# One token's table rows fetched by the sync engine instead of GpSimd

**Profile.** One profiled execution on the slowest core, in us unless ns is written; L12 is line 12 of the kernel. 1 busy time (PEld: TensorE's weight loads), 2 busy tenths in 40 slices (PEclk: granted clock), 3 DMA queues, 4 the chain that ended last, 5 costly groups with the idle time before them and its releaser, 6 DMA issues.

```text
span 8179.8 us, 143521 instructions
## 1 busy us (share of the span) xinstructions
PE 6603.0 (81%) x42008; PEld 5911.4 (72%) x42008; DVE 6563.5 (80%) x22984; ACT 2629.7 (32%) x7114; POOL 6057.3 (74%) x6344
## 2 busy tenths in 40 slices
PE   5888888888888888888888888888888888888875
PEld 4777777777777777777777777777777777777774
DVE  5888878888888888888888878888887888888872
ACT  3333332332332333333323323333333233233230
POOL 1777777777777777777777777777777777777776
PEclk7666666667666666676676676666766766766766
DMA  1222222222222222222222222222222222222221
GB/s 43 54 55 55 55 55 55 54 55 55 54 55 55 54 55 54 56 55 54 55 55 54 55 55 54 55 55 54 55 54 55 55 54 55 55 54 55 55 54 46
DMA packets 233706, 444.10 MB, mean 54 GB/s; under 512 B 118976, under 2 KB 131264, under 8 KB 232640
## 3 DMA queue, kind: packets, MB, share of 16 engines
q0 software_dynamic: 202752, 415.64, 19.4%
q1 hardware_dynamic: 22784, 16.10, 0.9%
q10 hardware_dynamic: 7296, 1.85, 0.1%
HBM read 431.33 MB, written 1.85 MB: 53 GB/s over the span
## 4 chain that ended last, share of the span: by engine, by line
POOL 63%; issue 22%; DVE 7%; PE 6%; ACT 1%; DMA 0%; POOLq 0%; DVEq 0%; SPq 0%; ACTq 0%
POOL G L430 63%; PE head_bank L1072 2%; PE row_bank L1072 1%; PE wide_bank L1072 1%; PE text_bank L1072 1%; DVE state L568 1%; DVE dt L597 0%; PE mix_bank L1072 0%; PE hidden_bank L1072 0%; DVE state L730 0%; DVE dense_w L807 0%; DVE state L726 0%; DVE topi L656 0%; DVE topi L657 0%; DVE left L644 0%
## 5 line engine op out<-in xcount | busy, mean ns | idle before, releaser
L430 POOL DMA_INDIRECT G<-table,rows x6336 | 6047.7, 954 | 2078.2 <-issue 1927.6
L1072 PE MATMUL head_bank<-spread,G 128*128 128x128 f32 x12672 | 1954.1, 322 | 260.0 <-DMA G<-table,rows 257.7
L1072 PEld LDWEIGHTS head_bank<-spread,G 128*128 128x128 f32 x12672 | 1889.0, 238 | 282.3 <-issue 281.0
L1072 PE MATMUL row_bank<-bc_parts,own_row 128*128 128x113 bf16 x4096 | 538.3, 292 | 377.2 <-DVE state L578 280.4
L1072 PEld LDWEIGHTS row_bank<-bc_parts,own_row 128*128 128x128 bf16 x4096 | 365.0, 135 | 543.5 <-DVE state L578 371.0
L1072 PE MATMUL text_bank<-hid,wide 128*128 128x77 f32 x2048 | 401.0, 357 | 349.8 <-ACT hid L909 349.8
L1072 PEld LDWEIGHTS text_bank<-hid,wide 128*128 128x128 f32 x2048 | 355.1, 261 | 396.8 <-ACT hid L909 396.5
L1072 PE MATMUL head_bank<-dense_w,dense_tab 128*128 128x113 f32 x4096 | 606.5, 322 | 0.4 <-issue 0.4
L1072 PEld LDWEIGHTS head_bank<-dense_w,dense_tab 128*128 128x128 f32 x4096 | 602.9, 239 | 1.2 <-issue 1.2
L863 ACT ACTIVATE sq<-cen 128x77 f32<-128x77 f32 x320 | 86.7, 271 | 1580.0 <-DVE cen L498 1576.3
L909 ACT ACTIVATE hid<-hidden_bank,wide 128x77 f32<-128x77 f32 x1024 | 249.0, 327 | 775.7 <-PE hidden_bank L1072 775.0
(11 more groups left out here) (230 smaller groups left out, 12878.6 us busy)
## 6 DMA issues: line engine op xcount, KB each, us to landing
G<-table,rows POOLq DMA_INDIRECT x6336
xin<-patches SPq DMA_DIRECT2D x64, 108.0 KB
wide<-wide_w SPq DMA_DIRECT2D x1, 3761.0 KB, 13.2
tok_i<-tokens SPq DMA_DIRECT2D x64, 38.5 KB
dense_tab<-table SPq DMA_DIRECT2D x2, 1024.0 KB, 21.6
fused<-res ACTq DMA_DIRECT2D x64, 28.2 KB
slim<-slim_w SPq DMA_DIRECT2D x1, 528.5 KB, 15.2
```

What stands on the lines that cost most here:

```text
L430: g.indirect_dma_start(out=G[:, j, :], out_offset=None, in_=table, in_offset=bass.IndirectOffsetOnAxis(ap=rows[:, p, t:t + 1], axis=0)).th ...
L1072: return t.matmul(o, lhsT, rhs, start=start, stop=stop)
```

**Starting point.**

| | before |
|---|---|
| time, median of three | 8176.17 us |
| profiled execution: its own time | 8181.59 us |
| profiled execution: span | 8179.8 us |
| TensorE busy | 6603.0 us (81%) |
| VectorE busy | 6563.5 us (80%) |
| ScalarE busy | 2629.7 us (32%) |
| GpSimd busy | 6057.3 us (74%) |
| mean granted TensorE clock, share of full speed | 0.681 |

**Reference program.**

```python
final_indices = jnp.take_along_axis(index, pk_idx, axis=-1)
final_scores = jax.nn.softmax(final_scores, axis=-1)
...
ind = indices + offsets[None, None, :, None]
k = jnp.einsum('bnhk,bnhkd->bnhd', kv_scores, keys_table[ind])
v = jnp.einsum('bnhk,bnhkd->bnhd', kv_scores, values_table[ind])
```

**Patch.** GpSimd issues 98 gathers per element: the seventh chunk has 10 tokens instead of 11, and the eighth, still of 10, begins one token earlier. The 99th slot of `G`, the last token's, is filled by the sync engine with 112 transfers of one row each. For each of them it reads the row number from `rows` into a register and issues a transfer from that row of the table. TensorE multiplies that slot in a matmul of its own, over 112 partitions, behind the last chunk. The sync engine's loads of patches and tokens stand in the same queue, ahead of the rows of the same element.

```diff
-CHUNKS = [14] * 4 + [11, 11, 11, 10]
+CHUNKS = [14] * 4 + [11, 11, 10, 10]
+LAST_ROWS = GP // 4
...
+        last_in = [sem(f"last_in{i}") for i in range(GP // LAST_ROWS)]
...
-            with sp.Fori(0, B // 2 - 1) as i:
+            def patches(b, p):
+                sp.wait_ge(*text_v.at(b, "tokens"))
+                sp.wait_ge(*text_p.at(b, "stream"))
+                load(b + 2, p)
+
+            def last_token(b, p):
+                sp.wait_ge(*key_v.at(b, "rows"))
+                if not first(b):
+                    sp.wait_ge(*sum_p.at(b - 1, f"c{len(CHUNKS) - 1}"))
+                sp.nop(nofuse=True)
+                for q in range(GP):
+                    row = sp.value_load(rows[q:q + 1, p, T - 1:T], min_val=0, max_val=H * NK * NK - 1)
+                    sp.dma_start(G[q:q + 1, len(TILES) - 1, :],
+                                 table[bass.ds(row, 1), :]).then_inc(last_in[q // LAST_ROWS], 16)
+
+            for b in range(2):
+                patches(b, b)
+                last_token(b, b)
+            with sp.Fori(1, B // 2 - 1) as i:
                 for p in range(2):
-                    sp.wait_ge(*text_v.at(i * 2 + p, "tokens"))
-                    sp.wait_ge(*text_p.at(i * 2 + p, "stream"))
-                    load(i * 2 + 2 + p, p)
+                    patches(i * 2 + p, p)
+                    last_token(i * 2 + p, p)
+            for b in range(B - 2, B):
+                last_token(b, b % 2)
...
                 v.wait_ge(*key_p.at(b, "rows_turn"))
                 if not first(b, 2):
-                    v.wait_ge(gathered[len(CHUNKS) - 1], (b - 1) * 16 * CHUNKS[-1])
+                    v.wait_ge(*sum_p.at(b - 2, f"c{len(CHUNKS) - 1}"))
                 v.tensor_copy(rows[:, p, :], mix_bank[:, 0:T]).then_inc(*key_v.of("rows"))
                 v.wait_ge(*key_p.at(b, "wts_turn"))
-                if not first(b, 2):
-                    v.wait_ge(*sum_p.at(b - 2, f"c{len(CHUNKS) - 1}"))
...
+                    if c == len(CHUNKS) - 1:
+                        for i in range(GP // LAST_ROWS):
+                            t.wait_ge(last_in[i], (b + 1) * 16 * LAST_ROWS)
+                        t.nop(nofuse=True)
+                        o = (T - 1) % BANK_TOKENS * H
+                        ins = mm(head_bank[(T - 1) // BANK_TOKENS][:, o:o + H], G[0:GP, len(TILES) - 1, :],
+                                 spread[0:GP, p, T - 1, :])
                     ins.then_inc(*sum_p.of(f"c{c}"))
```

**Effect.** The kernel now needs 34.9% more time.

The kernel with the change takes 11033.16 us (four runs, 11030.07 to 11037.84) against 8175.44 us of the kernel before, measured beside it. The ratio is 1.3495, with a 95% interval of 1.3479 to 1.3511.

What follows compares the result with a forecast made beforehand. GpSimd bounds the kernel before; with the change, turns of 24 us plus 112 rows at 1.06 us plus 3 us are 146 us, and 64 turns with 205 us at both ends give about 9500 us, range 8085 to 11000.

Steps and rivals of the forecast that it cites:

- What GpSimd's lost gather is worth: On GpSimd: 98 gathers instead of 99 save 1.26 us per element, 80 us in all, ending at 8095 us.
- The order of the steps: Sync engine queue: rows start after the previous element's last chunk, token load follows all 112; 125 us hold to 0.84 us/row.
- The 24 us: Start of a turn, before the rows: about 28 us from first token cast, less TensorE's 4 us wait for gathers.
- The strongest rival for the other side: Sync engine: register load under about 0.3 us, rows hide wholly in the turn, 8095 us; chance of faster 0.41.
- The price of a row: Sync engine: register load taken as 0.55 us plus transfers starting 0.51 us apart, 1.06 us per row.
- The bound of 0.67 us: Sync engine: upper bound for a register load, from the longest small transfer at the start; lower bound 0.18 us.
- the prediction's sum: Whole kernel: forecast time recomputed with the skill's register load floor of about 600 ns, some 9850 us.
- The load behind the rows: Sync engine queue: loading the tokens that VectorE casts at the next turn's start, after the 112 rows, some 3 us.
- the forecast's 146: Length of a turn in us: 24 us, plus 112 rows at 1.06 us, plus 3 us for the token load.
- the place of the token load: Sync engine queue: token load only behind the 112 rows sets the deadline, at most 0.84 us per row.

**Why the prediction was wrong.**

**The main cause.** The kernel is slower because the sync engine, which reads one row number into a register and issues one transfer at a time, needs 1.25 us per row, 141 us for the 112 rows of an element, where a whole turn of the kernel before lasts 125 us. Besides, the transfer of the next tokens stands behind those rows, and VectorE cannot begin the next turn without it (2835.1 us of waiting). With 84 rows instead of 112 the kernel took 8826.76 us instead of 11033.16, which is 1.23 us for each row and element. With the 112 transfers kept but from fixed rows, without the register loads, it took 8100.5 us. With all rows kept and only the token load put ahead of them, it took 9434.74 us.

**What GpSimd's lost gather is worth: right.** The prediction said 80 us less, 8095 us, if nothing else took over. With the last token neither fetched nor summed the kernel took 8094.9 us.

**The order of the steps: right, but one of its terms by luck.** It was forecast that the sync engine may start only after the last chunk of the element before, that the token load comes behind all rows, and that above some price per row the turn is the stretch up to that chunk (24 us), plus the rows, plus the load. In the turn shown of the kernel after these are 24.4 + 140.8 + 3.5 + 2.85 = 171.6 us; the mean turn is 170.6 us. The 24 us were meant as the 28 us of the kernel before less the 4 us that TensorE waits for gathers there, and the stretch is not made like that. TensorE's work around the start of a turn, before and then after (start, duration, what, and in brackets the wait ahead of it):

```profile
4018.24 5.71 PE L1072 MATMUL head_bank<-spread,G 128*128 128x128 f32 x34
4028.66 4.25 PE L1072 MATMUL head_bank<-spread,G 128*128 128x128 f32 x22 [4.71 <-DMA G<-table,rows]
4032.84 0.44 PE L1072 MATMUL text_bank<-onehot,slim 64*128 64x77 f32 x2
```

```profile
4021.00 8.01 PE L1092 MATMUL head_bank<-spread,G 128*128 128x128 f32 x54
4069.78 0.71 PE L1092 MATMUL text_bank<-onehot,slim 64*128 64x77 f32 x2 [40.76 <-DVE onehot L490]
```

Before, TensorE came to the tokens 13 us after their cast at 4019.9, behind sums of gathered rows. After, those sums were done 40 us before the cast at 4069.07. In their place stand 7.9 us of VectorE's work on the tokens and its counts, for which TensorE waited 5.6 us, and the rest ran at a lower clock. That 24 us became 24.4 is luck.

The strongest rival for the other side was that the rows hide wholly, and it needed a register load under 0.3 us. Hiding does happen where the rows are few enough: with 56 of the 112 rows, register loads and all, the kernel took 8089.2 us.

**The price of a row: the step that failed.** The term was mis-sized. The prediction took 1.06 us: 0.51 us for a transfer with what stands beside it, and 0.55 us for a register load, bounded between 0.18 and 0.67 us by other instructions of the same queue, for want of a row of its own. A row costs 1.24 to 1.26 us. Split in the same way, the transfer with its address arithmetic takes 0.45 us, a little less than forecast, and the register load 0.79 us: 493 ns for the load itself, 152 and 18 ns for register arithmetic and bound assertion, and the spaces between them. The difference of about 0.2 us times 112 rows is 22 us per turn. The bound of 0.67 us was drawn around one instruction, where the source line became several; even with it the sum comes only to a turn of 159 us and a time of some 10390 us. With 0.79 us for the load it gives a turn of 173 us and a time of some 11250 us, and a range up to there holds the result.

The Trainium skill, DMA: Bandwidth & Descriptors, section "Latency and other measured facts", puts the floor of a register load from a tensor at about 600 ns. The trace has 435 ns at the least and 493 ns in the median for that instruction, and the measurement decides. With that floor the prediction's sum was some 9850 us, also too low: the register arithmetic and the assertion beside the load, 170 ns and the spaces between them, were missing in both.

**The load behind the rows: too cheap.** The prediction gave it 3 us. The trace has 3.5 us from the last row to the issue and 2.85 us to the landing in the turn shown, and 4.1 us together in a turn without the loop's end. With the 22 us of the rows this accounts for the mean turn of 170.6 us against the forecast's 146. 2.44 us of the longer gap stand behind the branch at the loop's end, which comes once every second element. The Trainium skill, Runtime: NRT & Kernel Launch, section "Instruction fetch mechanics", says that a branch to a target outside the instructions at hand has to fetch them before execution goes on. The runs agree with that. With 56 rows, whose loop has over 672 instructions, the next one starts some 2.5 us after the branch, and with fixed rows and no register loads, whose loop has 224 transfers and little else, it starts 0.3 us after the same branch. The instruction queue moved 3.81 MB in the kernel before, 3.85 with fixed rows, 5.83 with 56 rows and 6.91 in the kernel after. That the fetch is what fills the gap was not tested further.

**Two limits, not one.** The prediction treated the place of the token load as what matters. With the token load put ahead of the rows and nothing else changed the kernel took 9434.74 us: 1598 us better than the change, still 1258 us worse than before. Its turn is 144.3 us, the rows' 141 us and what the sync engine itself has to do between the rows of two elements, 4.1 us where the loop ends. The last token has one place in `G`, which cannot be refilled before it is summed, but the sync engine waited for that only 20.0 us in the whole kernel: the queue is simply full. So 56% of the loss goes when the token load is moved alone, and the rest stays as long as the rows take longer than a turn. With 56 rows neither limit is reached, and the place of the token load costs nothing.

**What to carry to other kernels.**

A transfer whose address is read into a register is priced per row by everything that the queue executes for it, and the row count times that price has to be compared with the whole period of the pipeline before anything is moved; here 56 rows were free and 84 were not. When work goes to an idle queue, list what already stands in that queue and when it is needed: the deadline of the transfer behind may be tighter than that of the new work. The gain of taking work off the bottleneck can be measured by leaving that work out; it was 1.0% here, small against what 141 us in another queue can cost.

**What the hardware showed besides.**

TensorE's granted clock was lower where it had waited. After 40.8 us of waiting for what VectorE makes of the tokens it ran the first 26 us of the turn at a granted clock of 0.50, the lower level of 1.2 GHz; the kernel before, which had not waited there, had 0.76 in the same stretch of its turn. The two windows, of after and then of before (busy us and count of each engine; then granted clock, DMA share, GB/s):

```profile
4069.00:4095.00 26.00, 18.05 (x105) 14.82 (x105) 21.33 (x50) 5.47 (x19) 19.80 (x21) 0.50 0.20 54
```

```profile
4019.90:4046.00 26.10, 19.44 (x134) 16.96 (x133) 18.47 (x42) 2.81 (x11) 19.70 (x22) 0.76 0.21 57
```

The lower clock is a part of the loss that no run here isolates. An estimate of the most it can be: from the end of VectorE's counts to the first register load are 16.4 us, and if all of that went with the granted clock, 0.76 in the place of 0.50 would save 5.6 us per turn, some 360 of the 2858 us.
